# A feed-forward stage turned around: tokens on partitions, weights as the moving operand

**Trace summary.** One profiled execution on the slowest core, in us unless ns is written; L12 is line 12 of the kernel. 1 busy time (PEld: TensorE's weight loads), 2 busy tenths in 40 slices (PEclk: granted clock), 3 DMA queues, 4 the chain that ended last, 5 costly groups with the idle time before them and its releaser, 6 DMA issues.

```text
span 707.7 us, 11825 instructions
## 1 busy us (share of the span) xinstructions
PE 700.2 (99%) x3634; PEld 585.0 (83%) x3634; DVE 482.8 (68%) x1294; ACT 320.9 (45%) x941; POOL 353.3 (50%) x304
## 2 busy tenths in 40 slices
PE   9999999999999999999999999999999999999998
PEld 7788888888888888888888888888888888866775
DVE  5978676566666665666657656676656668769966
ACT  5875534443433343434344434343434346865432
POOL 1599743363654442636443425364524345648543
PEclk9999999999999999999999999999999999999999
DMA  8433311011211010102110101111101015000011
GB/s 303 141 90 104 90 31 31 16 45 30 75 45 31 18 31 26 45 30 60 45 45 16 30 30 45 30 45 45 61 16 31 1 41 164 0 1 1 0 60 60
DMA packets 19775, 35.51 MB, mean 50 GB/s; under 512 B 2651, under 2 KB 3931, under 8 KB 19731
## 3 DMA queue, kind: packets, MB, share of 16 engines
q1 hardware_dynamic: 19731, 35.01, 16.2%
HBM read 32.91 MB, written 2.10 MB: 49 GB/s over the span
## 4 chain that ended last, share of the span: by engine, by line
PE 93%; DVE 3%; POOL 2%; ACT 1%; issue 1%; DMA 0%; DVEq 0%; SPq 0%; ACTq 0%
PE ps L263 26%; PE ps L265 26%; PE ps L264 26%; PE ps L583 7%; PE ps L594 4%; PE ps L660 2%; PE ps L636 1%; POOL xres L1426 1%; POOL rstd L1420 1%; PE ps L570 1%; DVE o_l L1234 1%; ACT pr L950 0%; PE ps L489 0%; DVE xT_l L1089 0%; DMA stg<-in_stream 0%
## 5 line engine op out<-in xcount | busy, mean ns | idle before, releaser
L1491 POOL TENSOR_TENSOR pr<-pr,rc 128x512 f32<-128x512 f32 x64 | 66.7, 1042 | 277.3 <-DVE rc L1274 277.3
L897 ACT CAST pT_h<-ps 128x512 fp32r<-128x512 f32 x64 | 37.6, 587 | 241.0 <-PE ps L594 241.0
L1222 DVE TENSOR_TENSOR pT_l<-ps,pT_h 128x512 fp32r<-128x512 f32 x64 | 44.3, 692 | 101.1 <-ACT pT_h L897 101.1
L263 PE MATMUL ps<-wo_h,o_h 128*128 128x512 f32 x256 | 106.0, 414 | 1.5 <-DVE o_l L1234 1.2
L1431 POOL TENSOR_TENSOR qr<-qr,rot 128x512 f32<-128x512 f32 x80 | 102.5, 1289 | 3.8 <-DVE rot L1166 3.7
L263 PE MATMUL ps<-xT_h,wq_h 128*128 128x512 f32 x256 | 104.1, 406 | 0.0
L950 ACT ACTIVATE pr<-pr,nmx 128x128 f32<-128x128 f32 x256 | 100.0, 395 | 2.9 <-DVE nmx L1253 2.8
L265 PE MATMUL ps<-wo_h,o_l 128*128 128x512 f32 x256 | 100.4, 392 | 0.0
L264 PE MATMUL ps<-wo_l,o_h 128*128 128x512 f32 x256 | 100.2, 391 | 0.0
L265 PE MATMUL ps<-xT_h,wq_l 128*128 128x512 f32 x256 | 100.1, 391 | 0.0
L264 PE MATMUL ps<-xT_l,wq_h 128*128 128x512 f32 x256 | 99.7, 389 | 0.0
(11 more groups left out here) (156 smaller groups left out, 1522.8 us busy)
## 6 DMA issues: line engine op xcount, KB each, us to landing
stg<-in_stream SPq DMA_DIRECT2D x92, 256.0 KB, 2.6
xres<-in_x SPq DMA_DIRECT2D x8, 256.0 KB, 8.7
out<-ost SPq DMA_DIRECT2D x7, 256.0 KB, 2.1
first_w<-in_stream SPq DMA_DIRECT2D x4, 256.0 KB, 5.7
spm<-in_spmask SPq DMA_DIRECT2D x1, 1024.0 KB, 8.6
g_raw<-in_w1q SPq DMA_DIRECT2D x1, 688.0 KB, 3.7
g_raw<-in_w3q SPq DMA_DIRECT2D x1, 688.0 KB, 4.0
bg_raw<-in_bg_rows SPq DMA_DIRECT2D x1, 516.0 KB, 6.2
```

The lines of the kernel that those rows point to most:

```text
L263: pe.matmul(dst, a_hi, b_hi, start=first, stop=False)
L1222: dve.tensor_tensor(pT_l[:], ps[:, 4, :], f(pT_h[:]), ALU.subtract).then_inc(pT_lod, 1)
L1491: pool.tensor_tensor(pr[:, n % 2], pr[:, n % 2], rc[:, n % 2, :].rearrange("p (h a) -> p h a", a=1) .to_broadcast([P, HG, P]), ALU.mult).t ...
```

**Old kernel.**

| | before |
|---|---|
| median of 3 runs | 708.89 us (707.41 to 709.24) |
| the profiled execution | 709.52 us, span 707.7 us |
| granted TensorE clock | 0.999 of full |
| busy: PE, DVE, POOL, ACT | 99%, 68%, 50%, 45% |
| chain that ended last | PE 93%, DVE 3%, POOL 2%, ACT 1% |

**Reference program.**

```python
def _qlora_linear(x, wq, A, B):
    w = jnp.tile(wq, (1, 4))
    return x @ w.T + x @ A.T @ B.T * 0.5
# d = 512, h = 1376, r = 2;  w1q, w3q (1376, 128);  w2q (512, 344)
# a1, a3 (2, 512);  b1, b3 (1376, 2);  a2 (2, 1376);  b2 (512, 2)
x = layernorm(x2)                                  # x2 is the output of the attention stage
gate = silu(_qlora_linear(x, w1q, a1, b1))
up = _qlora_linear(x, w3q, a3, b3)
out = x2 + _qlora_linear(gate * up, w2q, a2, b2)
```

**Patch.** The feed-forward stage puts 128 tokens of one batch on partitions and moves 344 weight columns: 32 steps (8 batches, 4 quarters) in place of 24 tiles, again with 2 x (3 + 1) products each. VectorE multiplies in PSUM, ScalarE copies the result out for the sum over quarters, and VectorE forms the two low-rank sums along the columns with a multiply and reduce in one instruction, against rows of a2 that stand on all 128 partitions. The two sums are placed behind the 344 summed columns, three transposes for a batch bring features onto partitions, and the down product takes the low-rank term in as two more rows of its last tile: 3 x 3 products for a batch and no `lora_out`. The rows of a2 are gathered by 24 small transfers and copied over the partitions by further transfers, behind the load of the down weights. Each batch's down product comes three steps after its last quarter; the last batch's is cut into two pieces.

```diff
-        a2c = sb(r1, "a2c", [P, FT * 4, RANK])
-        gap_1 = sb(r1, "gap_1", [P, 52 * 256 - 7 * FF - KC * STK - TOK - FT * 4 * RANK])
+        a2_first = sb(r1, "a2_first", [P, FF])
+        gap_1 = sb(r1, "gap_1", [P, 52 * 256 - 8 * FF - KC * STK - TOK])
...
         g2_raw = sb(r3, "g2_raw", [P, FT, D])
-        bd_raw = sb(r3, "bd_raw", [STK, D])
-        gs_h = sb(r3, "gs_h", [P, FT, HALF], F32R)
-        v_s = sb(r3, "v_s", [STK, HALF], F32R)
+        gap_3 = sb(r3, "gap_3", [P, 512])
+        gs_h = sb(r3, "gs_h", [P, 2, FT * P], F32R)
+        gap_4 = sb(r3, "gap_4", [P, 2048 - 2 * FT * P])
         g2_h = sb(r3, "g2_h", [P, FT, D], F32R)
-        bd_s = sb(r3, "bd_s", [STK, D], F32R)
-        gs_l = sb(r3, "gs_l", [P, FT, HALF], F32R)
-        gap_3 = sb(r3, "gap_3", [P, 2 * 256])
-        gsum = sb(r3, "gsum", [P, FT, HALF])
-        lsec = sb(r3, "lsec", [P, 2, HALF])
-        sil = sb(r3, "sil", [P, 2, HALF])
-        gate = sb(r3, "gate", [P, 2, HALF])
-        prod = sb(r3, "prod", [P, HALF])
+        gap_5 = sb(r3, "gap_5", [P, 512])
+        gs_l = sb(r3, "gs_l", [P, 2, FT * P], F32R)
+        gap_6 = sb(r3, "gap_6", [P, 2048 - 2 * FT * P])
+        gsum = sb(r3, "gsum", [P, 2, FT * P])
+        gate = sb(r3, "gate", [P, 2, FQ])
+        sil = sb(r3, "sil", [P, 2, FQ])
...
-        UPS = FT * 4
+        STEPS = B * 4
+        EXT = FQ - (FT - 1) * P + RANK
         TAIL = SLOTS - B + 2
         table_col = {ACT.Gelu: 0, ACT.Exp: 1, ACT.Silu: 2}
         t3_bank = [7, 2, 7, 2, 7, 7, 7, 7]
-        down_bank = [4, 7, 4, 7, 4, 7, 0, 2]
-        l_bank, v_bank = [5, 6], [7, 3]
+        u_bank = [3, 7]
+        out_bank = [6] * (B - 1) + [7]
         def out_cols(b):
             parts = 2 if b == B - 1 else 1
             return [slice(p * D // parts, (p + 1) * D // parts) for p in range(parts)]
-        def up_of(i):
-            t = i % UPS // 4
-            return i // UPS, t, i % 4, min(P, FQ - t * P)
-        def alone(i):
-            return i % 2 == 0 or i % UPS == UPS - 1
-        def weighed(i):
-            return sum(2 if alone(j) else 1 for j in range(i + 1))
-        def aside(i):
-            return sum(not alone(j) for j in range(i + 1))
-        def added(i):
-            return sum(not alone(j) and j % UPS != 1 for j in range(i + 1))
+        SPREAD = [(1, 4), (4, 16), (16, 64), (64, P)]
+        def copies_at(rows):
+            return sum(until // filled - 1 for filled, until in SPREAD if filled < rows)
+        LATE = [s for s in range(1, STEPS) if s % 4 == 0 or s == 11]
+        def rows_of(t):
+            return P if t < FT - 1 else EXT
...
             sp.dma_start(bu_raw[:], bu_rows).then_inc(in_ff[1], 16)
-            sp.dma_start(a2c[:], a2_cols).then_inc(in_ff[3], 16)
+            for r, row in enumerate((a2_first, a2_second)):
+                for i in range(FT * 4):
+                    at_row = i % 4 * FQ + i // 4 * P
+                    rows = min(P, FQ - i // 4 * P)
+                    sp.dma_start(row[0:1, at_row:at_row + rows], a2_cols[0:rows, i, r:r + 1].rearrange("p o -> o p"),
+                                 allow_slow_non_contiguous=True).then_inc(in_ff[3], 16)
             sp.wait_ge(womm, SLOTS - B)
             sp.dma_start(g2_raw[:, 0:FT - 1, :], w2q[0:(FT - 1) * P].rearrange("(t p) n -> p t n", p=P))\
               .then_inc(in_ff[2], 16)
             sp.dma_start(g2_raw[0:FQ - (FT - 1) * P, FT - 1, :], w2q[(FT - 1) * P:FQ]).then_inc(in_ff[2], 16)
-            sp.dma_start(bd_raw[:], b2_rows).then_inc(in_ff[2], 16)
+            sp.dma_start(g2_raw[FQ - (FT - 1) * P:EXT, FT - 1, :], b2_rows[0:RANK]).then_inc(in_ff[2], 16)
+            sp.wait_ge(in_ff[3], RANK * FT * 64)
+            for filled, until in SPREAD:
+                for row, spread in ((a2_first, spread_first), (a2_second, spread_second)):
+                    if filled > 1:
+                        sp.wait_ge(spread, 16 * copies_at(filled))
+                    for start in range(filled, until, filled):
+                        sp.dma_start(row[start:start + filled, :], row[0:filled, :]).then_inc(spread, 16)
...
-            def up(i):
-                hf, t, j, rows = up_of(i)
-                cols = slice(j * FQ + t * P, j * FQ + t * P + rows)
-                toks = slice(hf * HALF, (hf + 1) * HALF)
-                if i == 0:
+            def up(s):
+                b, j = s // 4, s % 4
+                cols = slice(j * FQ, (j + 1) * FQ)
+                toks = slice(b * S, (b + 1) * S)
+                if s == 0:
                     pe.wait_ge(g_lo, 4)
-                if i % UPS == 0:
-                    pe.wait_ge(xs_lod, hf + 1)
-                if i >= 2:
-                    pe.wait_ge(gated, i - 1)
-                halves = ((0, g1_h, g1_l, bg_s, bg_lod), (1, g3_h, g3_l, bu_s, bu_lod))
-                for s, w_h, w_l, _, _ in halves:
-                    three(pe, ps[0:rows, 2 * s + i % 2, :], w_h[:, cols], w_l[:, cols], xs_h[:, toks],
-                          xs_l[:, toks], True, False)
-                if i % UPS == 0:
-                    pe.wait_ge(u_lod, hf + 1)
-                for s, _, _, rows_s, parts in halves:
-                    if i == 0:
-                        pe.wait_ge(parts, 1)
-                    mm = pe.matmul(ps[0:rows, 2 * s + i % 2, :], rows_s[:, cols], u_s[:, toks],
-                                   start=False, stop=True)
-                mm.then_inc(gu, 1)
-            def lora_out(hf):
-                if hf == 1:
-                    pe.wait_ge(gated, 2 * UPS)
-                pe.wait_ge(l_first, hf + 1)
-                pe.matmul(ps[0:STK, v_bank[hf], :], sel[:, 0, :], lora[:, 0, :], start=True, stop=False)
-                pe.wait_ge(l_second, hf + 1)
-                pe.matmul(ps[0:STK, v_bank[hf], :], sel[:, 1, :], lora[:, 1, :], start=False, stop=True)\
-                  .then_inc(vm, 1)
-            def down_rows(b, t):
-                if t == 0:
-                    if b == 0:
-                        pe.wait_ge(u_lod, 2)
-                        pe.wait_ge(g2_lo, FT)
-                    if 2 <= b < 6:
-                        pe.wait_ge(outd, b - 1)
-                    if b >= 6:
-                        pe.wait_ge(gated, 2 * UPS - 1)
-                pe.wait_ge(gs_lod, FT * (b // 4) + t + 1)
-                rows = min(P, FQ - t * P)
-                cols = slice((b % 4) * S, (b % 4 + 1) * S)
-                three(pe, ps[:, down_bank[b], :], gs_h[0:rows, t, cols], gs_l[0:rows, t, cols],
-                      g2_h[0:rows, t, :], g2_l[0:rows, t, :], t == 0, False)
-            def down_lora(b):
-                pe.wait_ge(bd_lo, 1)
-                pe.wait_ge(v3_lo, b // 4 + 1)
-                cols = slice((b % 4) * S, (b % 4 + 1) * S)
-                pe.matmul(ps[:, down_bank[b], :], v_s[:, cols], bd_s[:], start=False, stop=True)\
-                  .then_inc(down, 1)
+                if b % 4 == 0 and j == 0:
+                    pe.wait_ge(xs_lod, b // 4 + 1)
+                if s >= 2:
+                    pe.wait_ge(sild, s - 1)
+                first, second = ps[:, s % 2, 0:FQ], ps[:, 2 + s % 3, 0:FQ]
+                three(pe, first, xs_h[:, toks], xs_l[:, toks], g1_h[:, cols], g1_l[:, cols], True, False)
+                if s >= 3:
+                    pe.wait_ge(weighed, s - 2)
+                    pe.wait_ge(copied, s - 2)
+                three(pe, second, xs_h[:, toks], xs_l[:, toks], g3_h[:, cols], g3_l[:, cols], True, False)
+                if b % 4 == 0 and j == 0:
+                    pe.wait_ge(u_lod, b // 4 + 1)
+                if s == 0:
+                    pe.wait_ge(bg_lod, 1)
+                    pe.wait_ge(bu_lod, 1)
+                pe.matmul(first, u_s[:, toks], bg_s[:, cols], start=False, stop=True)
+                pe.matmul(second, u_s[:, toks], bu_s[:, cols], start=False, stop=True).then_inc(gu, 1)
+            def transpose_g(b):
+                if b == 0:
+                    pe.wait_ge(padded, 1)
+                pe.wait_ge(gsd, 3 * (b + 1))
+                pe.wait_ge(vd, b + 1)
+                if b >= 1:
+                    pe.wait_ge(gs_lod, b)
+                for t in range(FT):
+                    cols = slice(t * P, (t + 1) * P)
+                    mm = pe.transpose(ps[:, 5, cols], gsum[:, b % 2, cols], ident)
+                mm.then_inc(gtr, 1)
+            def down_hi(b, tiles):
+                for t in tiles:
+                    hi = gs_h[0:rows_of(t), b % 2, t * P:(t + 1) * P]
+                    pe.matmul(ps[:, out_bank[b], :], hi, g2_h[0:rows_of(t), t, :], start=(t == 0), stop=False)
+                    pe.matmul(ps[:, out_bank[b], :], hi, g2_l[0:rows_of(t), t, :], start=False, stop=False)
+            def down_lo(b, tiles):
+                for t in tiles:
+                    mm = pe.matmul(ps[:, out_bank[b], :], gs_l[0:rows_of(t), b % 2, t * P:(t + 1) * P],
+                                   g2_h[0:rows_of(t), t, :], start=False, stop=(t == FT - 1))
+                return mm
```

(392 more changed lines are left out.)

13 lines of the change are left out of this document (4 added, 9 removed).

**Predicted.** The prediction took TensorE to bound the feed-forward stage: -6.1 us of its work, +1.5 us lost between engines and +2 us at the end make -2.6 us, so 706.3 us, range 702.0 to 712.0.

**After the run.** New time over old: 0.9944, so faster.

The kernel after takes 703.94 us (703.88 to 704.15, 4 runs) beside 708.33 us of the kernel before on the same chip (707.41 to 709.24, 4 runs): ratio 0.9944, 95% interval 0.9931 to 0.9957.

What follows compares the result with a forecast made beforehand.

Steps and rivals of the forecast that it cites:

- TensorE is the limit, by distances of starts: Feed-forward stage: TensorE's products start back to back, weight loads hidden; 344 columns should cost about 0.157 us a product.
- The sum of the work: TensorE in the feed-forward stage: up -4.1, down -1.8, closing products -3.4, transposes +3.2 us; 6.1 us less, to about 65 us.
- VectorE beside TensorE in the steady part: Feed-forward batches: VectorE 7.4 us beside TensorE's 7.5 us; so even, they lose perhaps 0.2 us a batch, +1.5 us.
- the coupling that it named: Feed-forward stage: TensorE and VectorE are coupled by three banks, part of the loss of perhaps 0.2 us a batch.
- the strongest way to the other side: Feed-forward stage: PSUM reductions take 0.7 us and more, VectorE sets the pace at 8.6 us a batch, about 714 us; slower overall 0.23.
- The end: Last batch of the feed-forward stage: waits for four reductions, a sum, a transpose and two splits in series, +2 us.
- Waits all told: Feed-forward stage: +1.5 us lost between TensorE and VectorE over the batches and +2 us at the end.
- The rows of a2 in time: Feed-forward stage: the replicated rows of a2 should be there in time; no cost was charged.

**Why the prediction was right, and which sizes were off.**

The forecast was 706.3 us, 2.6 us less than the 708.89 us it started from; measured were 703.94 us against 708.33 us, 4.4 us less, of which 3.7 us come from the feed-forward stage. The stage is counted here from the start of its first up product to the start of TensorE's last product: 72.07 us before and 68.38 us after. (The forecast put the last product of the old kernel at 704.3 us; it starts at 704.03.) The direction was right and the time was in the range; the gain was taken too small.

**Main cause.** The feed-forward stage is bound by TensorE, and the change takes away the products that closed the low-rank sums: four full-precision products with a selecting matrix (3.4 us) and eight products that added the term to the output (1.8 us). In the old kernel, leaving just these out gave 702.63 us against 707.43 us (ratio 0.9936, 0.9920 to 0.9953) and a stage 4.9 us shorter, more than the 3.7 us of the whole change. In the new kernel, the same amount of TensorE work put back gave 708.87 us against 708.33 us (ratio 1.0007, 0.9997 to 1.0018) and a stage of 73.0 us, 4.6 us longer than the new one's and 0.9 us longer than the old one's. Turning the stage around is worth what it lets go; its fewer columns only pay for its transposes and its new waits.

**TensorE is the limit, by distances of starts: right.** Up products of 344 columns were put at 0.157 us, from distances of 0.231 us at 512 and 0.119 us at 256 columns. The timeline after has eight in 1.27 us, 0.158 us each, so the weight loads stayed hidden. The Trainium skill, page "TensorE: Matmul & The Clock Gate", section "Back-to-back issue gap", gives N / 2.4 + 2.5 ns for an isolated product, by an estimate 146 ns for 344 columns and 216 ns for 512, and 131 ns for 512 columns in a sustained stream. Measured here were 158 and 229 ns, so the first rule is low by 12 to 13 ns and the second doesn't hold in this stream of fp32r products.

**The sum of the work: right within 0.6 us.** Forecast were -4.1 (up), -1.8 (down), -3.4 (closing) and +3.2 us (transposes), -6.1 in all. Counted in the traces: -3.7, -1.8, -3.4, +2.2, -6.7 us. The transposes were taken at 0.4 us for three. In the steady part the next product starts 0.25 us behind the first of them and the one after it comes 0.08 us late, 0.33 us in all, of which the 2.2 us hold 0.27; the rest is counted with the waits.

**VectorE beside TensorE in the steady part: mis-sized.** The forecast had the two engines nearly even and let that cost 0.2 us a batch. A reduction was put at 0.55 us, for 1.55 us a step and 7.4 us a batch, beside TensorE's 7.5 us. It measured 0.43 us, its accumulator read hidden behind the next instruction, 1.30 us a step. With the sum, the split and the output of a batch (0.16, 0.46 and 0.6 us) that makes 6.4 us beside TensorE's 7.65 us, the distance of successive batches' transposes. So VectorE has slack over a batch. It isn't free of charge all the same: in the fourth step of each of the last five batches one product waits 0.17 us for the PSUM bank that the reductions still read, close to the 0.2 us of the forecast, through the coupling that it named. With the second low-rank sum of 28 of the 32 steps formed over 8 columns in place of 344, VectorE had almost 10 us less to do, which took the batches from 7.65 to 7.48 us and the stage down by 0.7 us. With a reduction at 0.43 us the strongest way to the other side, a reduction of 0.7 us that makes VectorE the limit at about 714 us, did not come about.

**The end: near in size, wrong in mechanism.** The forecast charged 2 us to four reductions, their sum, a transpose and two splits in series. Behind the start of the last up product TensorE waits and hands over for 2.1 us, 1.7 us more than before. But with both low-rank sums of the last batch formed over 8 columns in place of 344 the stage was only 0.6 us shorter, and the longest wait, 1.1 us in front of the first transposes, stayed: that the size of the term came out was luck. That wait belongs to ScalarE's copy of the second last quarter (0.45 us), GpSimd's add (0.91 us) and VectorE's last add (0.52 us), which the forecast left out.

**Waits all told.** Forecast were +3.5 us; what the stage holds beyond TensorE's own work is 2.1 us before and 5.1 us after, +3.0 us: +1.7 at the end, where 2 were forecast, and some +1.4 in the rest, where 1.5 were (the parts are rounded). Of that rest only the 0.17 us a batch are the loss that was described; two waits early in the stage, for the reductions and for GpSimd's add, delay the products by 0.5 us each, once. With the work's -6.7 us that is -3.7 us. When 5.0 us of further products were added to the new kernel, its stage grew by 3.4 us, so part of these waits are slack that more TensorE work would fill.

**The rows of a2 in time: right.** The last of the copies over the partitions is issued at 626.3 us, the DMA engines are at rest from 629 us on, and VectorE's first gate starts at 632.2 us, right behind VectorE's work of the stage before: no transfer holds it.

**The rest of the measured gain.** The two profiled executions differ by 1.8 us before the stage starts, where both kernels run the same instructions: in the old one products of 512 columns started 0.42 us apart until 9.8 us, in the new one 0.23 us apart from 6.6 us. The old kernel's four runs beside the new one lie in two pairs, near 707.6 and 709.1 us, the new one's within 0.3 us. Against the lower pair the gain is 3.7 us, as in the stage. That the other 0.7 us come from this difference between executions is not shown.

**What to carry to other kernels.**

Price a layout by the full account of the bounding engine: here fewer moving columns (-3.7 us) were more than eaten by transposes (+2.2 us) and waits (+3.0 us), and the gain came from products that the new layout no longer needs. Fewer columns on TensorE alone do not pay where the others keep theirs: 456 in place of 512 columns in the old kernel took 4.4 us of work away and shortened the stage by 2.05 us. For engines beside the limit use the distance of starts of like instructions, and look for the end's price in the chain that opens the last transposes, not in the longest list of instructions.

**What was not expected of the hardware.**

A multiply-and-reduce of 344 columns from PSUM costs VectorE no more than a plain multiply: starts 0.43 us apart, with the 82 ns read of the sum starting together with the next instruction.

TensorE ran its first products at the lower of its two levels (1.2 and 2.4 GHz) for a time that differs between executions: 0.42 us apart until 9.8 us in one and until 7.1 us in another, and 0.23 us apart from 5.9 to 6.6 us on in the others. In all of them idle products had run until 5.0 to 5.2 us and a wait of 0.45 to 0.70 us for the first operands lay between; the granted clock reads 1.00 both in the slow stretch of the old kernel's trace and in the same stretch of the new one's. What decides it stays open. The Trainium skill, page "TensorE: Matmul & The Clock Gate", section "Back-to-back issue gap", gives N / 1.2 ns for the lower level, by an estimate 427 ns for 512 columns; the slow products here agree with 420 to 430 ns.
